# Lower query part ahead of the latent output; the FFN's h turned by DMA; tile 0's gate products between the last output products

**Profile.** The page is one execution under the profiler, slowest core; times in us unless marked ns, Lnnn a source line. Parts: engine busy times, 40 slices in busy tenths (PEclk is TensorE's granted clock), DMA queues, the critical chain, the costliest instruction groups (busy, mean ns, idle before and its releaser), DMA issues.

```text
span 780.6 us, 17967 instructions
## 1 busy us (share of the span) xinstructions
PE 697.1 (89%) x6033; PEld 431.0 (55%) x6058; DVE 589.1 (75%) x1373; ACT 492.4 (63%) x1147; POOL 344.0 (44%) x570
## 2 busy tenths in 40 slices
PE   3865969999999999899999999998879999999994
PEld 1343466676666666566666666666334444444442
DVE  6667777887888887788887888887377777777752
ACT  0655556666576566487787787786546666656562
POOL 2054045565565466365465456454222323333331
PEclk9985899999999999999999999999999999999998
DMA  9976014424324414414414424433200000000000
GB/s 306 356 247 186 3 35 112 104 70 127 109 47 128 121 34 128 122 35 128 122 34 128 121 47 121 115 66 96 49 1 14 28 13 27 27 13 27 13 28 27
DMA packets 89428, 68.54 MB, mean 88 GB/s; under 512 B 71728, under 2 KB 74928, under 8 KB 89264
## 3 DMA queue, kind: packets, MB, share of 16 engines
q1 hardware_dynamic: 86064, 57.63, 26.7%
q0 software_dynamic: 3328, 10.49, 4.5%
HBM read 47.08 MB, written 4.19 MB: 66 GB/s over the span
## 4 chain that ended last, share of the span: by engine, by line
PE 30%; issue 21%; POOL 19%; ACT 13%; DVE 12%; SPq 2%; DMA 1%; POOLq 1%; ACTq 0%; DVEq 0%; another core or an unknown queue 0%
PE bank L629 14%; PE bank L647 7%; POOL tA L1005 5%; POOL pr_all L1036 5%; POOL qrt L1008 4%; ACT pr_all L830 3%; ACT win L799 2%; POOL cs_sb L979 2%; DVE win L1414 2%; PE bank L461 2%; DVE tB L1407 2%; PE bank L638 2%; DVE x_all L1550 1%; DMA vo<-in_ctxT 1%; PE bank L624 1%
## 5 line engine op out<-in xcount | busy, mean ns | idle before, releaser
L552 PE MATMUL bank<-vo,win 128*128 128x512 f16 x768 | 176.2, 379 | 4.0 <-DVE win L1414 4.0
L830 ACT ACTIVATE pr_all<-bank,nm,factors 128x96 f32<-128x96 f32 x256 | 106.9, 427 | 103.4 <-DVE nm L1443 103.4
L552 PEld LDWEIGHTS bank<-vo,win 128*128 128x128 f16 x768 | 73.0, 98 | 80.9 <-DVE win L1414 5.2
L1005 POOL TENSOR_TENSOR tA<-tA,tB 128x256 f32<-128x256 f32 x64 | 49.9, 780 | 153.6 <-DVE tB L1407 153.6
L629 PE MATMUL bank<-tern,xnT 128*128 128x512 bf16 x495 | 113.6, 380 | 1.7 <-issue 1.1
L1414 DVE TENSOR_TENSOR win<-bank,win 128x512 f16<-128x512 f32 x64 | 44.3, 692 | 69.9 <-ACT win L799 69.9
L629 PEld LDWEIGHTS bank<-tern,xnT 128*128 128x128 bf16 x512 | 47.5, 98 | 60.1 <-issue 7.3
L1040 POOL TENSOR_TENSOR psplit<-pr_all,psplit 128x384 f16<-128x384 f32 x64 | 58.5, 914 | 48.8 <-ACT psplit L805 48.8
L1585 DVE SCALAR_TENSOR_TENSOR vo<-bank,small,vo 128x512 f32<-128x512 f32 x64 | 47.9, 750 | 39.4 <-PE bank L629 34.4
L500 PE MATMUL bank<-qcs,projw 128*128 128x128 f16 x768 | 75.3, 220 | 0.0
L892 ACT ACTIVATE vo<-bank,small 128x512 f32<-128x512 f32 x64 | 43.8, 685 | 41.3 <-PE bank L629 41.2
(11 more groups left out here) (239 smaller groups left out, 1631.3 us busy)
## 6 DMA issues: line engine op xcount, KB each, us to landing
stage<-in_gate SPq DMA_DIRECT2D x16, 512.0 KB, 4.1
stage<-in_val SPq DMA_DIRECT2D x16, 512.0 KB, 4.8
stage<-in_outw SPq DMA_DIRECT2D x16, 512.0 KB, 5.7
vo<-in_ctxT SPq DMA_DIRECT2D x4, 1024.0 KB, 10.6
tern<-in_wo SPq DMA_DIRECT2D x1, 4096.0 KB, 24.6
stage<-in_uqT SPq DMA_DIRECT2D x1, 1536.0 KB, 14.6
x_all<-in_itok SPq DMA_DIRECT2D x1, 1024.0 KB, 5.2
pt_sb<-psplit SPq DMA_TRANSPOSE x64, 3.1
```

Source lines behind the costliest of these rows:

```text
L552: mm = nc.tensor.matmul(ps_out[:, :], ol[u % 2][:, q, j, :], vo[:, h, w, :], start=(h + w + q == 0), stop=(h == H - 1 and w == 1))
L830: ins = nc.scalar.activation(pr[u % 2][:, j * KW:(j + 1) * KW], ps_s[u % 2][:, j * KW:(j + 1) * KW], ACT.Exp, scale=sexp, bias=nm[u % 2][: ...
L1005: nc.gpsimd.tensor_tensor(tA[:, :, :], tA[:, :, :], tB[:, :, :], ALU.add).then_inc(S["rope_sum"], 1)
```

**Starting point.**

| | us |
|---|---|
| median of three runs | 782.66 (782.63 to 782.80) |
| the profiled execution, its own time | 782.4 |
| its span | 780.6 |
| TensorE busy in the span | 697.1 (89%) |
| VectorE, ScalarE, GpSimd busy | 589.1, 492.4, 344.0 |
| TensorE busy in 130 to 340 and in 340 to 540 (first stage) | 199.1 of 210, 190.7 of 200 |
| TensorE busy in 540 to 560 and in 560 to 580 (passage to the FFN) | 14.8 and 15.9 of 20 |
| TensorE busy in 640 to 680 (FFN) | 39.3 of 40 |
| first bias products of two following FFN tiles start at | 677.99 and 690.55 |
| last FFN tile: the reciprocal for its rounding starts, y starts | 764.74, 772.01 |

**Reference program.**

```python
x = x + _L0_xattn_ref(_layernorm(x), ctx_2048, itok, ...)
x = x + _L0_ffn_ref(_layernorm(x), gate_w, gate_b, val_w, val_b, out_w, out_b)

def _L0_xattn_ref(q, kv, seg_id, ...):         # 4 x 512 queries, 512 keys, 16 heads
    kv_c, q_c = kv @ W_kvc, q @ W_dq           # widths 128 and 192
    ...                                        # scores of key k and query q count only where
    good = (k_ids <= qs) & (k_ids >= qs - 8)   # k lies in the 8 rows up to the query's segment
    attn = softmax(where(good, scores, -1e30))
    return concat_heads(attn @ v) @ W_o

def bit_linear(x, w, b):
    scale_x = 127.0 / max(abs(x), axis=-1)                   # per row
    x_dq = clip(round(x * scale_x), -128, 127) / scale_x
    gamma_w = mean(abs(w))
    w_dq = clip(round(w / gamma_w), -1, 1) * gamma_w         # ternary weights
    return x_dq @ w_dq.T + b

h = silu(bit_linear(x, gate_w, gate_b)) * bit_linear(x, val_w, val_b)   # 512 -> 2048
y = bit_linear(h, out_w, out_b)                                         # 2048 -> 512
```

**Change tried.** In the first stage `q_low` is called before `latent_out` in unit 2. At the passage the first pair of tile 0's gate products goes ahead of the second-last output product, and the second pair ahead of the last one. In the FFN ScalarE rounds h in one pass and writes the whole numbers as bfloat16 in a second pass; SyncE turns each half by a DMA transpose; `down` is cut into two halves, the second of them one tile later. The last tile's h is still turned by TensorE, with VectorE and ScalarE sharing the rounding and the copies.

```diff
+            def turn_h(t, n):                                   # SyncE
+                sp.wait_ge(S["hq_ready"], 2 * t + n + 1)
+                wait(sp, S["down_half"], 2 * t - 1 + n)
+                sp.dma_start_transpose(hqT[:, 8 * n:8 * n + 8, :], hq16[:, 1024 * n:1024 * n + 1024]).then_inc(S[f"hqT_ready{n}"], 16)
...
-                out_proj(U - 2, T - 1, NU - 2)                  # TensorE, passage
...
                 gate_val(0, 0)
+                out_proj(U - 2, T - 1, NU - 2)
                 pe.wait_ge(S["kv_ready"], T)
                 mix(U - 1, T - 1)
+                gate_val(0, 1)
                 out_proj(U - 1, T - 1, NU - 1, ended=S["op_last"])
...
-            def ffn(t, par, first=False, last=False):           # TensorE
-                if not first:
+            def ffn(t, behind=2, last=False):
+                if behind:
                     gate_val(t, 0)
-                    turn_h(t - 1, 1 - par)
-                gate_val(t, 1)
+                if behind == 2:
+                    down(t - 2, 1)
+                if behind:
+                    gate_val(t, 1)
                 if not last:
                     turn_xq(t + 1)
-                if not first:
-                    down(t - 1)
...
+                if behind:
+                    down(t - 1, 0)
...
             def hq_out(t, par, n):                              # ScalarE
                 act.wait_ge(S["sh_done"], t + 1)
                 half = h_sb[par][:, n * 1024:(n + 1) * 1024]
-                nc.scalar.activation(half, half, ACT.Identity, scale=sh, bias=magic[:, 2:3]).then_inc(S["hq_ready"], 1)
+                nc.scalar.activation(half, half, ACT.Identity, scale=sh, bias=magic[:, 0:1]).then_inc(S["h_round"], 1)
+                act.wait_ge(S["h_round"], 2 * t + n + 1)
+                wait(act, S[f"hqT_ready{n}"], 16 * t)
+                nc.scalar.activation(hq16[:, n * 1024:(n + 1) * 1024], half, ACT.Identity, bias=magic[:, 1:2]).then_inc(S["hq_ready"], 1)

             def ffn(t, par, first=False, last=False):
                 if not first:
+                    hq_out(t - 1, 1 - par, 0)
                     silu(t, 0)
-                silu(t, 1)
-                if not first:
-                    hT_out(t - 1, 0)
-                    hT_out(t - 1, 1)
+                    silu(t, 1)
+                    hq_out(t - 1, 1 - par, 1)
                 silu(t, 2)
                 silu(t, 3)
                 if not last:
                     xqT_out(t + 1)
-                hq_out(t, par, 0)
-                hq_out(t, par, 1)
...
                         if W == 1 and g < NG - 1:               # VectorE, first stage
                             latent_low(i, g + 1)
                             rope_low(i, g + 1)
+                            if g == 2 and not last:
+                                q_low(i + 1)
...
-                        if u % W == 0 and g == 2 and not last:
+                        if u % W == 0 and g == 2 and not last and W > 1:
                             q_low(i + 1)
...
             def ffn(t, par, ended=2, turn=True, norms=True):    # VectorE
+                if turn:
+                    quant_x(t + 1)
+                if ended:
+                    chunk(t, par, 0)
+                    chunk(t, par, 1)
+                max_h(t, par, 1)
                 if ended == 2:
                     finish(t - 2)
                 if ended:
                     scale_o(t - 1)
-                if turn:
-                    quant_x(t + 1)
-                chunk(t, par, 0)
-                if not ended:
-                    dve.wait_ge(S["op_last"], 1)
-                    add_out(T - 1, S["op_last"], 1)
-                chunk(t, par, 1)
-                max_h(t, par, 1)
                 if norms:
                     stats(t + 2, S["bn2"], S["aggr2"], S["veps2"])
                 chunk(t, par, 2)
                 chunk(t, par, 3)
                 max_h(t, par, 3)
+                if not ended:
+                    add_out(T - 1, S["op_last"], 1)
```

More of the change, by code:

```diff
@@ L88, in build @@
         vo_banks = (ps_s[0], ps_s[1], ps_pt, ps_out)
-        ps_g, ps_v, ps_tr = (ps_qa, ps_s[0]), (ps_qb, ps_s[1]), (ps_pt, ps_ol)
+        ps_g, ps_v = (ps_qa, ps_s[0]), (ps_qb, ps_s[1])
+        ps_tr = (ps_pt, ps_ol)
         ps_o, ps_xt = bank[6:8]
@@ L156, in build @@
         ctx_sb = vof.rearrange("p (b k n) -> p b k n", b=BATCH, k=KD)
[L157 to L160, removed]
+        h_sb = [vof[:, 4096 * n:4096 * n + 2048] for n in range(2)]
+        h_low = h_sb[1].bitcast(F16).rearrange("p (n two) -> p n two", two=2)[:, :, 0]
+        s_sb = [vof[:, 2048 + 512 * n:2560 + 512 * n] for n in range(2)]
+        hqT = vof[:, 6144:7168].bitcast(BF16).rearrange("p (k n) -> p k n", k=FK)
+        hq16 = vof[:, 3072:4096].bitcast(BF16)
         stf = stage[:, :, :].rearrange("p m c -> p (m c)")
@@ L280, in build @@
             s_ready h_ready mh_part mh_done dh_done sh_done op_last
-            hq_ready tr_done hqT_ready o_done so_ready xb_ready y_ready""".split()
+            h_round hq_ready hqT_ready0 hqT_ready1 last_round0 last_round1 last_turn last_hqT0 last_hqT1 down_half so_ready xb_ready y_ready""".split()
         S = {n: sem(n) for n in names}
@@ L362, in _ @@
             sp.dma_start(ob_sb, out_b.partition_broadcast(P)).then_inc(S["bias_ld"], 16)
+            def turn_h(t, n):
+                sp.wait_ge(S["hq_ready"], 2 * t + n + 1)
+                wait(sp, S["down_half"], 2 * t - 1 + n)
+                sp.dma_start_transpose(hqT[:, 8 * n:8 * n + 8, :], hq16[:, 1024 * n:1024 * n + 1024]).then_inc(S[f"hqT_ready{n}"], 16)
+            for t in range(T - 1):
+                for n in range(2):
+                    turn_h(t, n)
         @block.tensor
@@ L631, in gate_val @@
                         mm.then_inc(S[done], 1)
[L633 to L636, removed]
-                    for k in range(8):
-                        mm = nc.tensor.transpose(ps_tr[b][:, :].bitcast(F16)[:, k * P:(k + 1) * P],
-                                                 h_low[par][:, (8 * b + k) * P:(8 * b + k + 1) * P], identh[:, :])
-                    mm.then_inc(S["tr_done"], 1)
@@ L642, in down @@
[L642 to L648, removed]
-            def ffn(t, par, first=False, last=False):
-                if not first:
+            def down(t, n, last=False):
+                if n == 0:
+                    wait(pe, S["y_ready"], t)
+                if last:
+                    pe.wait_ge(S[f"last_hqT{n}"], 1)
+                else:
+                    pe.wait_ge(S[f"hqT_ready{n}"], 16 * (t + 1))
+                for k in range(8 * n, 8 * n + 8):
+                    mm = nc.tensor.matmul(ps_o[:, :], hqT[:, k, :], tern_o[:, k, :], start=(k == 0), stop=(k == FK - 1))
+                mm.then_inc(S["down_half"], 1)
@@ new lines, in turn_last @@
+            def turn_last():
+                for n in range(2):
+                    pe.wait_ge(S[f"last_round{n}"], 1)
+                    for k in range(8):
+                        mm = nc.tensor.transpose(ps_tr[n][:, :].bitcast(F16)[:, k * P:(k + 1) * P],
+                                                 h_low[:, (8 * n + k) * P:(8 * n + k + 1) * P], identh[:, :])
+                    mm.then_inc(S["last_turn"], 1)
+            def ffn(t, behind=2, last=False):
+                if behind:
@@ L652, in ffn @@
                     gate_val(t, 0)
-                    turn_h(t - 1, 1 - par)
-                gate_val(t, 1)
+                if behind == 2:
+                    down(t - 2, 1)
+                if behind:
+                    gate_val(t, 1)
                 if not last:
                     turn_xq(t + 1)
-                if not first:
-                    down(t - 1)
+                if behind == 1:
+                    pe.wait_ge(S["out_added"], T)
+                if behind:
+                    down(t - 1, 0)
@@ L665, in _ @@
                 phase1(1)
[L667 to L676, removed]
+            ffn(0, behind=0)
+            ffn(1, behind=1)
+            with pe.Fori(2, T - 1) as t:
+                ffn(t)
+            ffn(T - 1, last=True)
+            down(T - 2, 1)
+            turn_last()
+            down(T - 1, 0, last=True)
+            down(T - 1, 1, last=True)
         @block.scalar
@@ L874, in phase1 @@
                 tile(T - 1, last=True, terns=True)
-                silu(0, 0, T * NU - W)
+                silu(0, 0, (T - 1) * NU + (2 if W == 1 else 6))
+                silu(0, 1)
                 ol_high(T * NU - 1, (NU - 1) % 2)
@@ L892, in silu @@
                 nc.scalar.activation(s_sb[c % 2], ps_g[c % 2][:, :], ACT.Silu, scale=sgv[:, 0:1]).then_inc(S["s_ready"], 1)
[L894 to L898, removed]
             def hq_out(t, par, n):
@@ L933, in _ @@
             ffn(T - 1, 1, last=True)
-            hT_out(T - 1, 0)
-            hT_out(T - 1, 1)
+            act.wait_ge(S["sh_done"], T)
```

(35 more changed lines are left out.)

**After the run.** New time over old: 0.960, so faster.

The changed kernel took 750.71 us, the median of four runs (750.37 to 752.01), against 782.64 us of the kernel before (781.62 to 782.80): a ratio of 0.960 with a 95% interval of 0.958 to 0.961, 31.9 us less.

What follows compares the result with a forecast made beforehand. The prediction took TensorE to bound both stages, with the loop through the rounding becoming the FFN's limit after the change. Its sum was 782.7 - 8 - 6 - 10.5 - 1 = 757 us, range 749 to 767.

Steps and rivals of the forecast that it cites:

- TensorE bounds both stages: Whole kernel: TensorE is busy about 95% of the first stage and 98% of the FFN, so its work and few waits set the time.
- First stage: moving the lower queries ahead: Unit 3: `project` waits for `q_low` behind `latent_out`, about 1 us a tile, 13.5 us in all; 8 us counted as gain.
- Passage: the second pair of tile 0 some 8 us sooner: Passage to the FFN: gate products fill the waits for the last latent outputs; 6 us counted as gain.
- the last addition to x: Passage: it then stands in VectorE's way, so 6 us are counted of some 8 us.
- TensorE's work falls to 11.45 us: FFN, per tile: without the 16 transposes of 1.06 us, TensorE's work falls from 12.56 to about 11.45 us.
- the loop through the rounding sets 11.8 us: FFN: 6.83, 2.6 and 2.26 us make 11.7; with friction the period is 11.8 us, 10.5 us gained over 14 tiles.
- friction: FFN: some friction takes the period from the loop's 11.7 us to 11.8 us.
- The way to a slower kernel: FFN: second pass and VectorE's new order stretch the rounding loop to 13.8 us a tile, 785 us; slower by over 0.2%: 0.04.
- A DMA transpose lands in 3.1 us: FFN, turning h: a DMA transpose lands in 3.1 us and has over 3 us of room.
- End: the last tile's shared rounding: Last FFN tile: its shared rounding and the dropped index copy give 1 us.

**Why the prediction was right, and which sizes it had wrong.**

The kernel went from 782.6 to 750.7 us. The forecast was 757 us with a range of 749 to 767, from four gains that sum to 25.5 us; in the traces they came to 32.0. The main cause is that work and waits left TensorE, through whose work the time runs in all three places: transposes of h in the FFN (13.7 us), waits around the last output products at the passage (6.2 us), and a wait in each attention tile (11.3 us).

- **TensorE bounds both stages.** Right for the FFN of the kernel before. With 16 transposes a tile put back on TensorE, their result unused, the kernel took 763.3 us, 12.6 more than the full change, and the FFN tile grew from 11.60 to 12.40 us, against 12.57 before. In the first stage TensorE's wait did cost time, as the next point shows; once it is gone, another wait of about half a microsecond a tile, for the rotary part, keeps TensorE from being the only limit.
- **First stage: moving the lower queries ahead removes a wait of 1 us a tile, of which about half is kept, 8 us.** The mechanism was right, with the giving back at the rotary part of the next scores; the size was off. From the scores to `project` 1.20 us went away, not the 0.96 of the listed wait, which is counted from the modelled end of the matmul before it (without a wait, `project` starts 0.16 us ahead of that end); 0.45 us came back at the next scores. Kept were 0.75 us a tile, 11.3 us in all. With this edit alone the kernel took 773.5 us, and its 15 tiles were 11.3 us shorter as well.
- **Passage: the second pair of tile 0 some 8 us sooner, 6 us kept.** Right in mechanism; that the size was met so closely is in part luck. The pair starts at 552.15, which is 7.6 us sooner than before once the first stage's 11.4 us are taken off (571.11 - 552.15 - 11.4); of that 6.2 us last until tile 1. As the forecast had it, the last addition to x stood in VectorE's way: it ran at 558.74 for 0.75 us, ahead of tile 0's row maximum. The 6.2 us already hold a loss of 1.1 us to a lower granted clock in the last attention tile, for which the forecast had no term. With TensorE's order put back alone the kernel took 757.99 us, 7.3 us more than the full change. By an estimate from that run's trace some 6 us of these are the order's own, and 1.4 us came from the clock, which fell there behind a wait of 2.50 us.
- **FFN: TensorE's work falls to 11.45 us, but the loop through the rounding sets 11.8 us.** The order of the two was right, but by 0.09 us only: with ScalarE's rounding left out the tile takes 11.51 us, TensorE's own work, against 11.60 in the full change. The forecast's 11.45 doesn't follow from its own figures, as 12.56 less 1.06 is 11.50, which is about what the run measured. The step that was mis-sized is the loop. From the second pair to the rounding it took 6.84 us (forecast 6.83). The two passes with the wait between took 2.41 us (652.82 to 655.23), not 2.6: the second reads 1.15 us, the gap between them is 0.11 us, and the silu begins before the second pass's row has ended. The silu and chunks took 2.35 us (forecast 2.26). That is 11.60 us; the forecast also added 0.1 us for friction that didn't come. Over 14 tiles this makes 13.7 us rather than 10.5. The way to a slower kernel that the forecast named, a loop stretched to 13.8 us by ScalarE's second pass and VectorE's new order, didn't come about.
- **A DMA transpose lands in 3.1 us and has room.** Right: 3.0 us. The first half's second pass ends at 655.32, and `down` needs it at 661.66.
- **End: the last tile's shared rounding and the dropped index copy give 1 us.** It was 0.8 us, read from the trace; no run tests it alone.

On where to turn h, the Trainium skill ("VectorE: DVE Perf Modes", section "The three transpose paths") gives 390 ns for a 128x128 bf16 transpose on TensorE and 1309 ns by DMA, and the same page's section "Rules for kernel authors" prefers TensorE where the result may go to PSUM. By these figures 16 transposes on TensorE would be 6.2 us, an estimate; here they cost 1.06 us in the stream of matmuls, 66 ns each, and the measurement decides. The choice went the other way than that rule: eight blocks by DMA, landing in 3.0 us on a queue with nothing else to do in the FFN, were better for the kernel than 0.53 us on the engine that sets the time.

**What to carry to other kernels.**

Where one engine sets the time, look at its work that another path can do at more latency but off the loop, and delay its consumer by a tile; then add up the dependent loop beside it, as it is likely to be the next limit (here 11.60 us for the loop against 11.51 for TensorE's own work). Where an engine waits at a join of two stages, independent products of the next stage can stand in that gap, if the buffers they write are already free. A listed wait may understate what its removal gives (here 1.03 us listed and 1.20 gained): measure from start to start.

**What the runs showed of the hardware.**

After about the same idle time, 2.17 us before the scores of unit 2 of the last tile in the kernel before and 2.18 us in the changed one, TensorE's granted clock stayed at 1.00 in one and averaged 0.79 in the next unit of the other. Columns: window, its length, busy time (instructions) of TensorE, weight loads, VectorE, ScalarE, GpSimd, granted clock, DMA share, GB/s. Before:

```profile
535.12:543.53 8.41, 6.24 (x65) 4.17 (x65) 6.34 (x14) 5.76 (x14) 3.53 (x5) 1.00 0.17 34
543.53:550.38 6.85, 6.52 (x69) 4.44 (x70) 5.29 (x14) 5.75 (x16) 3.83 (x8) 1.00 0.20 38
```

After:

```profile
523.71:532.13 8.42, 6.24 (x65) 4.18 (x65) 6.35 (x14) 5.76 (x14) 3.55 (x5) 1.00 0.34 34
532.13:540.12 7.99, 7.99 (x70) 6.15 (x71) 5.29 (x14) 6.28 (x16) 4.27 (x9) 0.79 0.17 33
```

The unit grew from 6.85 to 7.99 us, 1.1 us. Between 533.20 and 536.40 us of it the granted clock was 0.51, about the lower of its two levels (1.2 and 2.4 GHz). All six traces have this wait, of 2.17 or 2.18 us. The unit behind it took 7.98 or 7.99 us in four of them (also with the lower queries alone, with TensorE's order put back and with the rounding left out) and 6.85 us in two (the kernel before and the run with the idle transposes), though the kernel with the idle transposes has the changed kernel's program up to there. The DMA share ahead of it doesn't tell them apart: it was 0.17 in the run with the lower queries alone, where the clock fell, and 0.32 in the run with the idle transposes, where it didn't. It is the same with a wait of 2.50 us ahead of the second-last output product: with TensorE's order put back the product behind it was 1.4 us longer, and with the lower queries alone it was not.

The Trainium skill ("TensorE: Matmul & The Clock Gate", Part 1) says that the activity monitor runs freely and doesn't restart with the kernel, so that the same work can meet the change of clock at different points. The traces fit that, as the idle time and the work just ahead of it were equal and the outcome wasn't; they don't show the cause. So about 1 us of difference between such kernels may be the clock's, not the edit's.
